# Layer 3's expert rows: indirect scatter into expert order replaced by indirect gathers by token number

**Profile.** One profiled execution on the slowest core, in us unless ns is written; L12 is line 12 of the kernel. 1 busy time (PEld: TensorE's weight loads), 2 busy tenths in 40 slices (PEclk: granted clock), 3 DMA queues, 4 the chain that ended last, 5 costly groups with the idle time before them and its releaser, 6 DMA issues. The chain is left out here.

```text
span 5698.0 us, 58897 instructions
## 1 busy us (share of the span) xinstructions
PE 4359.2 (77%) x18640; PEld 2870.1 (50%) x18640; DVE 3235.9 (57%) x6106; ACT 2114.7 (37%) x4158; POOL 1202.7 (21%) x1467
## 2 busy tenths in 40 slices
PE   1447355996784988879998898998787596889477
PEld 1335244775111767767775222223576465666366
DVE  7867244114897559731115898995787245453423
ACT  0003122113783045522223887888555011111222
POOL 1566666650220001000000111110010210000142
PEclk9868777997787989979998898899898798999788
DMA  8204243116443745320001443443453235462276
GB/s 351 103 1 162 93 134 88 39 38 208 158 155 113 241 167 196 117 45 0 0 0 58 157 156 124 165 159 94 164 191 128 88 109 177 148 199 90 107 221 203
DMA packets 460063, 733.30 MB, mean 129 GB/s; under 512 B 114081, under 2 KB 258974, under 8 KB 453004
## 3 DMA queue, kind: packets, MB, share of 16 engines
q1 hardware_dynamic: 410012, 690.18, 36.8%
q0 software_dynamic: 30096, 19.30, 1.2%
q10 hardware_dynamic: 19680, 20.48, 1.1%
HBM read 587.26 MB, written 147.21 MB: 129 GB/s over the span
## 5 line engine op out<-in xcount | busy, mean ns | idle before, releaser
L1459 PE MATMUL l2g_a_agg_acc<-all_x,l2g_a_h 128*65 128x512 f32 (+1 forms) x1400 | 644.3, 585 | 23.8 <-ACT l2g_a_agg_flat L1484 21.1
L429 POOL DMA_INDIRECT table<-first_count,first_cell x416 | 449.0, 1079 | 385.9 <-DVE first_cell L377 148.8
L1556 DVE SCALAR_TENSOR_TENSOR all_x<-all_x,l2g_a_agg_counts 128x512 f32<-128x512 f32 (+1 forms) x700 | 404.6, 625 | 121.6 <-ACT all_x L1507 121.0
L1496 ACT ACTIVATE l2g_a_agg_z<-l2g_a_agg_z 128x512 f32<-128x512 f32 (+1 forms) x700 | 344.3, 538 | 141.1 <-PE l2g_a_agg_z L1439 115.8
L1507 ACT ACTIVATE all_x<-l2g_a_agg_z 128x512 f32<-128x512 f32 (+1 forms) x700 | 353.7, 569 | 0.1
L2039 DVE SCALAR_TENSOR_TENSOR all_x<-l1f_moe_py,l1f_gate,all_x 128x256 f32 x200 | 96.7, 483 | 442.5 <-PE l1f_moe_py L1996 442.5
L892 PE MATMUL l3g_agg_acc<-l3g_agg_halves,l3g_agg_exact 128*128 128x512 f32 x1250 | 304.4, 398 | 51.6 <-DVE l3g_agg_exact L945 46.6
L1459 PEld LDWEIGHTS l2g_a_agg_acc<-all_x,l2g_a_h 128*65 128x65 f32 x1400 | 169.3, 144 | 285.9 <-issue 206.1
L1690 PE MATMUL l1g_gat_agg_acc<-l1g_gat_h,l1g_gat_agg_p 128*128 128x257 f32 x1250 | 284.8, 388 | 21.1 <-DVE l1g_gat_agg_p L1777 14.2
L1690 PE MATMUL l2g_b_agg_acc<-l2g_b_h,l2g_b_agg_p 128*128 128x257 f32 x1250 | 283.3, 387 | 19.6 <-DVE l2g_b_agg_p L1777 12.8
L2023 ACT ACTIVATE l1f_moe_hid<-l1f_moe_ph,l1f_vec 128x640 f32<-128x640 f32 x160 | 141.3, 883 | 420.9 <-PE l1f_moe_ph L2010 420.9
(11 more groups left out here) (790 smaller groups left out, 9264.8 us busy)
## 6 DMA issues: line engine op xcount, KB each, us to landing
l3g_agg_counts<-table SPq DMA_DIRECT2D x250, 320.0 KB, 3.4
l2g_a_agg_counts<-table SPq DMA_DIRECT2D x300, 256.0 KB, 4.4
table<-counting_eye_rows SPq DMA_DIRECT2D x25, 1600.0 KB, 37.3
l0g_agg_counts<-table SPq DMA_DIRECT2D x125, 320.0 KB
l1g_agg_counts<-table SPq DMA_DIRECT2D x125, 320.0 KB, 3.4
l2g_a_mask<-far SPq DMA_DIRECT2D x50, 800.0 KB, 4.4
l1g_gat_agg_counts<-table SPq DMA_DIRECT2D x150, 256.0 KB, 3.9
l2g_b_agg_counts<-table SPq DMA_DIRECT2D x150, 256.0 KB
```

Of the source, the lines that this page charges most:

```text
L429: pool.indirect_dma_start(self.table, bass.IndirectOffsetOnAxis(ap=self.cell[:, b, p:p + 1], axis=0), self.count(b, p), None, bounds_check ...
L1459: pe.matmul(to, rhs(t, r * per + h), p[:, u % n_p, 0:n], start=(t == 0), stop=(t == nt - 1), skip_group_check=True).then_inc(summed, 1)
L1496: act.activation(z[:, u % nz, 0:n], z[:, u % nz, 0:n], ACT.Relu, scale=1.0 - SLOPE).then_inc(bent, 1)
L1556: dve.scalar_tensor_tensor(out=w, in0=w, scalar=1.0, in1=counts[:, b % n_counts, 0:n], op0=ALU.min, op1=ALU.mult).then_inc(weighted, 1)
```

**Old kernel.**

| what | value |
|---|---|
| median of 3 runs | 5677.74 us |
| lowest and highest run | 5672.43 and 5683.52 us |
| profiled execution, span from first to last instruction | 5698.0 us |
| mean granted TensorE clock of the profiled execution | 0.882 |

**Reference program.**

```python
def _L3_ffn_ref(features, router_w1, ..., expert_b3):
    E, D, H, TOP_K = (6, 256, 256, 2)
    rh = relu(features @ router_w1 + router_b1)
    expert_logits = softmax(rh @ router_w2 + router_b2, axis=-1)
    top_w, top_i = top_k(expert_logits, TOP_K)
    routing_weights = softmax(top_w, axis=-1)
    h1 = relu(einsum('bsd,edh->bseh', features, expert_w1) + expert_b1)
    h2 = relu(einsum('bseh,ehf->bsef', h1, expert_w2) + expert_b2)
    expert_out = einsum('bsef,efo->bseo', h2, expert_w3) + expert_b3
    sel = take_along_axis(expert_out, top_i[:, :, :, None], axis=2)
    return sum(sel * routing_weights[..., None], axis=2)
...
x = x + _L3_ffn_ref(_layernorm(x, axis=-1)[None], ...)[0]
```

**Change tried.** The normalised rows are written to `few_in` once, in their own order, during `layernorm`; the blanks, the four extra columns and the 50 indirect writes are gone. Each place is split into a lane (place modulo 128) and a column (place divided by 128). VectorE makes one-hot tiles of both for every row, TensorE multiplies them and sums over the 25 tiles, and the product holds, for every place, the number of the row that lies there. By these numbers GpSimd gathers a block's rows with two indirect reads of 128 rows each, up to 8 blocks ahead. The numbers of the second choice are made while blocks 3 to 8 of the first run (`turn_at` = 5). A block's result is no longer multiplied by the rows' weights; they are applied when `few_out` is read back and summed. The first choice's half of `few_out` is read back beside the last blocks (`back` = 27), and its sums are spread over the last iterations of VectorE's loop; the second half follows after the last block.

```diff
                                 sp.dma_start(dst, src).then_inc(c.loaded[i], 16)
                                 c.n_loaded[i] += 16

-            if blank is not None:
-                tile, nobody, places = blank
-
-                @block.gpsimd
-                def _(pool):
-                    pool.memset(tile, 0.0).then_inc(blank_set, 1)
-                    pool.wait_ge(blank_set, 1)
-                    pool.memset(nobody, NOBODY).then_inc(blank_set, 1)
-
+            if kept is not None:
                 @block.sync
                 def _(sp):
-                    sp.wait_ge(blank_set, 2)
-                    for place in places:
-                        sp.dma_start(place, tile).then_inc(c.loaded[0], 16)
+                    for t in range(0, T, G1):
+                        sp.wait_ge(done, t + G1)
+                        sp.dma_start(kept[:, t:t + G1, :], xn[:, t:t + G1, :]).then_inc(c.loaded[0], 16)
                         c.n_loaded[0] += 16

             @block.vector
...
-        per3 = (NP + 6 * (BLOCK - 1)) // BLOCK
-        c.few_in = nc.dram_tensor("few_in", (2 * per3 * BLOCK, WIDE), F32, kind="Internal").ap()
+        c.few_in = nc.dram_tensor("few_in", (NP, D), F32, kind="Internal").ap()
         c.few_out = nc.dram_tensor("few_out", (2 * NP, D), F32, kind="Internal").ap()
-        c.few_landed = [top.cx.enter_context(nc.semaphore(f"few{i}_landed")) for i in range(2)]
...
-        xn = s.sb("xn", [P, T, WIDE])
-        put = s.sb("put", [P, T, 2], U32)
+        xn = s.sb("xn", [P, T, D])
+        place = s.sb("place", [P, T, 2])
+        share = s.sb("share", [P, T, 2])
...
-            blank = q.sb("blank", [P, 12, WIDE])
-            every = c.few_in.rearrange("(p r) d -> p r d", p=P)
-            layernorm(nc, "l3f_ln", c, x, xn[:, :, 0:D], xt, blank=(
-                blank[:], blank[:, :, D:WIDE], [every[:, r:r + 12, :] for r in range(0, 2 * per * BLOCK // P, 12)]))
+            layernorm(nc, "l3f_ln", c, x, xn, xt, kept=c.few_in.rearrange("(p t) d -> p t d", p=P))
             product_fm(nc, "l3f_r1", [xt[:, k] for k in range(KD)], w1, rh, ACT.Relu, b1)
...
-                for i in range(2):
-                    pool.iota(xn[:, :, D + 2 * i], pattern=[[1, T]], base=i * NP, channel_multiplier=T,
-                              allow_small_or_imprecise_dtypes=True)

             @block.vector
...
                 link(dve.tensor_reduce(place[:].rearrange("p t c -> p (t c)"), pos[:].rearrange("p t c e -> p (t c) e"), AX, ALU.add))
-                link(dve.tensor_copy(put[:], place[:]))
                 link(dve.tensor_tensor(ends[:], at[:], used[:], ALU.add))
                 for i in range(2):
                     link(dve.tensor_tensor(behind[:, i * per:(i + 1) * per, :], over_last(number[:, i * per:(i + 1) * per], ne),
...
-                dve.tensor_copy(xn[:, :, D + 1], tmp[:])
-                dve.tensor_tensor(xn[:, :, D + 3], ratio[:], tmp[:], ALU.mult)
+                dve.tensor_copy(share[:, :, 0], tmp[:])
+                dve.tensor_tensor(share[:, :, 1], ratio[:], tmp[:], ALU.mult)
...
+def split_places(dve, link, place, whole, low, high, below):
+
+    link(dve.tensor_scalar(whole, place, 1.0 / P, None, ALU.mult))
+    link(dve.scalar_tensor_tensor(out=low, in0=whole, scalar=-float(P), in1=place, op0=ALU.mult, op1=ALU.add))
+    link(dve.tensor_scalar(below, low, 0.0, None, ALU.is_lt))
+    link(dve.scalar_tensor_tensor(out=low, in0=below, scalar=float(P), in1=low, op0=ALU.mult, op1=ALU.add))
+    link(dve.scalar_tensor_tensor(out=high, in0=below, scalar=-1.0, in1=whole, op0=ALU.mult, op1=ALU.add))
+
...
+    nh = per * rt
...
+    back, turn_at = per + HELD + 1, T // G1
...
             @block.sync
             def _(sp):
-                def load_rows(i):
-                    sp.dma_start(rows[:, i % RING], c.few_in[i * BLOCK:(i + 1) * BLOCK, :].rearrange("(p t) d -> p t d", t=rt)
-                                 ).then_inc(rows_in[i % RING], 16)
+                def load_back(i):
+                    for g in range(T // G1):
+                        sp.dma_start(both[i][:, g * G1:(g + 1) * G1, :], homes[:, i, g * G1:(g + 1) * G1, :]
+                                     ).then_inc(y_in[g], 16)

                 for i in range(nb):
                     k = i % RING
                     if i >= RING:
                         sp.wait_ge(res_ready, i - RING + 1)
-                        if i % per == 0:
-                            sp.wait_ge(put_done, i // per + 1)
-                        load_rows(i)
+                    if i == back + RING:
+                        sp.wait_ge(some_put, 1)
+                        load_back(0)
                     e = sp.value_load(owner[0:1, i:i + 1], min_val=0, max_val=5)
                     for j in range(3):
                         sp.dma_start(w[:, k, j], a[f + f"expert_w{j + 1}"][ds(e, 1)].rearrange("o (k p) n -> p (o k) n", p=P)
                             sp.dma_start(b[:, k, j], a[f + f"expert_b{j + 1}"][ds(e, 1), :].rearrange("o (k p) -> p (o k)", p=P)
                                          ).then_inc(w_in[k], 16)
                     sp.dma_start(b3[:, k], a[f + "expert_b3"][ds(e, 1), :].to_broadcast([P, D])).then_inc(w_in[k], 16)
-                    if i == RING - 1:
-                        sp.wait_ge(put_done, 1)
-                        for j in range(RING):
-                            load_rows(j)
                 sp.wait_ge(all_put, 1)
+                load_back(1)
                 for g in range(T // G1):
-                    for i in range(2):
-                        sp.dma_start(both[i][:, g * G1:(g + 1) * G1, :],
-                                     homes[:, i, g * G1:(g + 1) * G1, :]
-                                     ).then_inc(y_in[g], 16)
-                for g in range(T // G1):
-                    sp.wait_ge(x_ready, 2 * (g + 1))
+                    sp.wait_ge(x_ready, T + (g + 1) * G1)
                     n = min(G1, full - g * G1)
...
             @block.gpsimd
             def _(pool):
+                def gather(i):
+                    choice, j = divmod(i, per)
+                    pool.wait_ge(tokens_set, choice + 1)
+                    if i >= RING:
+                        pool.wait_ge(turned, i - RING + 1)
+                    for t in range(rt):
+                        pool.indirect_dma_start(rows[:, i % RING, t, :], None, c.few_in,
+                                                bass.IndirectOffsetOnAxis(ap=token[:, choice, j * rt + t:j * rt + t + 1], axis=0),
+                                                bounds_check=NP - 1, oob_is_err=True).then_inc(rows_in[i % RING], 16)
+
...
                 pool.wait_ge(c.loaded[0], c.n_loaded[0])
-                for i in range(2):
-                    for t in range(T):
-                        pool.indirect_dma_start(c.few_in, bass.IndirectOffsetOnAxis(ap=put[:, t, i:i + 1], axis=0),
-                                                xn[:, t, :], None, bounds_check=nb * BLOCK - 1, oob_is_err=True
-                                                ).then_inc(c.few_landed[i], 16)
-                    pool.wait_ge(c.few_landed[i], 16 * T)
-                    pool.sem_inc(put_done, 1)
+                for i in range(RING):
+                    gather(i)
                 for i in range(nb):
+                    if i + RING < nb:
+                        gather(i + RING)
+                    if i == back:
+                        for k in range(HELD):
+                            pool.wait_ge(c.res_landed[k], 16 * rt * len(range(k, per, HELD)))
+                        pool.sem_inc(some_put, 1)
+                    choice, j = divmod(i, per)
                     pool.wait_ge(res_ready, i + 1)
                     for t in range(rt):
-                        pool.indirect_dma_start(c.few_out, bass.IndirectOffsetOnAxis(ap=ids[:, i % HELD, t:t + 1], axis=0),
+                        pool.indirect_dma_start(c.few_out,
+                                                bass.IndirectOffsetOnAxis(ap=home[:, choice, j * rt + t:j * rt + t + 1], axis=0),
                                                 res[:, i % HELD, t, :], None, bounds_check=2 * NP - 1, oob_is_err=False
                                                 ).then_inc(c.res_landed[i % HELD], 16)
...
             @block.tensor
             def _(pe):
+                def find(choice):
+                    for g in range(T // G1):
+                        pe.wait_ge(marked, choice * (T // G1) + g + 1)
+                        for t in range(g * G1, (g + 1) * G1):
+                            last = pe.matmul(py[:, 0].rearrange("p t d -> p (t d)")[:, 0:2 * nh], low_hot[:, t, :],
+                                             marks[:, t].rearrange("p v n -> p (v n)"), start=(t == 0), stop=(t == T - 1),
+                                             skip_group_check=True)
+                    last.then_inc(found_ps, 1)
+
+                find(0)
                 for i in range(nb + 3):
```

(134 more changed lines are left out.)

1 line of the change is left out of this document (removed).

**Effect.** Run time went down by 0.64%.

The changed kernel took 5643.16 us (median of 4 runs, 5640.17 to 5646.32) where the kernel before took 5677.05 us beside it. The ratio is 0.9936 with a 95% interval of 0.9923 to 0.9949, which is 29 to 44 us less; the medians differ by 34 us. The forecast was 5638 us, 40 us less.

The account below looks back on a forecast made before the run. Wait, 36 blocks and tail set the end, with TensorE bounding the blocks at about 5.6 us each. Sum: -34 + 3 - 9 = -40 us, hence 5638 us; 5626 to 5660 us 8 times in 10.

Parts of the forecast that it names:

- The new wait: Front, places to first turning: splitting, one-hot tiles, products and naming about 12 us, then gathers and landing; first block about 5411.
- The old wait: Front of the kernel before: places at about 5391, first rows turned at 5445.5, 54 us later; gain 34 us.
- What held the old first block: Front of the kernel before: indirect writes come first; SyncE reads rows only at 5437.7, behind them and eight blocks' weights.
- The second choice's products: Between the blocks, on TensorE: 25 products for the second choice, an estimated 3 us lost.
- The end: Tail behind the blocks, 31 us at 315 GB/s: one half moved ahead takes a third, about 9 us.
- GpSimd near its limit: Blocks: four transfers, 5.1 us, fit; if a gather costs twice a write, 7.7 us a block, ending near 5697 us.

**Why the prediction was right in direction and a little too large.**

**The cause.** The time fell because the first block of experts no longer waits for 25 indirect writes to be issued and to land. With the gathers alone and the old end the kernel took 5655.89 us against 5674.69 (ratio 0.997, 0.9959 to 0.9981); with the new end alone and the old writes 5664.82 us (0.9988, 0.9979 to 0.9997). In the profiles, the wait from the last step on the rows' weights to the first turning went from 42.0 to 20.6 us, the end behind the last product from 37.4 to 28.4 us, and the blocks between went up from 204.5 to 209.0 us: 26 us less in all. The timings say 34 us (29 to 44) and, in more rounds, 28 us (21 to 36). The first of these lies above 26 us with its whole interval, and no run shows where its remaining few microseconds come from; the starts of the stage scatter over 12 us in eight profiles of all these kernels.

**The new wait, right.** The forecast costed splitting, one-hot tiles and naming at 12 us, and with two gathers and their landing put the first block at 20 us. Its own terms add up to 22.4 us (12, twice 1.28, and at most 7.8 for the landing). Measured: 11.7 us to the numbers, 1.0 to the first gather, 2.4 for the two, 5.5 to the first turning, 20.6 us in all. Costing VectorE by the element from another operation of the same trace, at 1.17 ns, was good enough: a compare of 640 elements took 0.83 us, 1.3 ns each.

**The old wait, mis-sized.** The forecast took 54 us, from the only profile at hand, and so a gain of 34. Profiled again, the same kernel waited 42.0 us, and the variant that kept the writes and changed only the end waited 43.0 us. The first profile, with a span of 5698.0 us, had been slower than every timed run (5683.5 us at most). The gain of this term is 21 us, not 34. It is the step that made the sum too large. With 21 in its place, and 4.5 us lost in the blocks for the 3 that were forecast, the sum is 26 us, or some 5651 us; that the forecast of 5638 us came within 5 us of the first timing's 5643.16 is partly luck.

**What held the old first block.** The forecast named the writes and, behind them, SyncE's queue of weights. In the kernel before, reading the rows behind five blocks' weights in place of eight gave a wait of 37.2 us and a ratio of 0.9991 (0.9982 to 1.0001). So by the profiles 5 us of the 21 are the order and the landing among the weights, which the timing alone does not confirm, and the other 16 to 17 us are the writes. Only in the slow first profile did the queue of weights itself hold the rows, for 10 us after the writes had landed.

**The second choice's products, mis-sized, and a wait not listed.** The products that find the second choice's row numbers, between blocks, were put at 3 us, without a working. They take 0.80 us on TensorE, from 5448.55 to 5449.35. Timeline of the changed kernel, TensorE alone:

```profile
5448.55 0.98 PE L3362 MATMUL l3f_moe_py<-l3f_moe_marks,l3f_moe_low_hot 128*128 128x72 bf16 x25
5449.35 0.63 PE L3375 MATMUL l3f_moe_pt<-all_ident,l3f_moe_rows 128*128 128x128 f32 x4
```

But the blocks still lost 4.5 us, since rows now come block by block: TensorE's order puts the turning of block 1 ahead of block 0's first product, and it waited 2.81 us there. The two make 3.6 of the 4.5 us. Most of the rest is the granted clock, which stands at 0.50, the lower level, when TensorE starts from a long wait: the first product then took 3.62 us, where the kernel before, profiled again and busy without a break from its first turning, took 2.84. Among the kernels with the old writes, too, the blocks are longer where that product was slower: 2.84 us with 204.5, 3.52 with 205.1 (rows read sooner), 3.78 with 205.6 (new end). The windows of the changed kernel up to that product's end, and of the kernel before, profiled again, over its first product (the granted clock is third from the end):

```profile
5402.61:5406.50 3.89, 1.11 (x4) 0.71 (x4) 0.69 (x1) 0.00 (x0) 3.03 (x3) 0.50 0.87 285
5406.50:5411.06 4.56, 4.53 (x14) 3.67 (x15) 0.69 (x1) 0.00 (x0) 3.48 (x4) 0.50 1.03 326
...
5429.92:5432.76 2.84, 2.84 (x11) 2.39 (x11) 0.69 (x1) 0.00 (x0) 2.04 (x3) 0.69 1.05 403
```

In its second profile the changed kernel waited 1.48 and 0.39 us for rows and ran block 2's turning too at 0.50; its blocks took 208.9 us all the same.

**The end, right.** The forecast was 9 us for one half of the read-back moved ahead of the last block; the profiles give 9.0 us (37.4 to 28.4), and with the old end put back the changed kernel's end is 38.6 us. The working was looser than the result: a third of the forecast's 31 us is 10.3 and not 9, and bytes were not all of it, since the tail now moves at 231 GB/s where it moved at 315.

**GpSimd near its limit, right, and a real danger.** The forecast said 5.1 us of transfers in a block of 5.6 would just fit, unless a gather cost twice a write. A gather held GpSimd for 1.03 us and a write for 0.97, and the four take about 5.3 of 5.62 us. With 2.4 us more of GpSimd work a block, the block took 7.55 us and the kernel 5709.4 us, slower than the kernel before: 59.5 us more in the blocks, of which 35 are waits for rows, 10 a wait for the read-back that GpSimd released late, and 14 slower products, mostly where the granted clock was below full. Gathers eight blocks ahead covered the slower pace for some eleven blocks; after that they no longer helped.

**What to carry to other kernels.**

Before a wait is put into a sum, compare the span of the profiled execution with the timed runs: where it lies above all of them, a wait in it may be longer than usual, and the term should be given a range (here 42 to 54 us). A gather needs only its own rows to land, where this scatter had to be complete before any block could be read; that brought the wait from 42.0 to 20.6 us, although the gathers need row numbers that cost 11.7 us first. When the gathers move to an engine that also writes results, add up that engine's time for a block against the pace of the engine that bounds it, and count the pauses between transfers.

**What was not expected of the hardware.**

An indirect read of 128 rows of 1 KB held GpSimd for 1.03 us and an indirect write for 0.97 to 1.0 us at the median, with 0.30 us between two of either kind where nothing held it (four of them fill 5.3 us of a 5.62 us block); but the reads' landing varied from 3.1 to 7.2 us, 4.6 us at the median. One unchanged kernel showed waits of 54.4 and 42.0 us at the same place in two executions, and in the slower one ScalarE took up a finished product 5 us late, for a reason that the trace does not name.
